# Two turned banks copied before the attention and six within it, with the weight parts made in the state space stage

**Profile.** One profiled execution on the slowest core, in us unless ns is written; L12 is line 12 of the kernel. 1 busy time (PEld: TensorE's weight loads), 2 busy tenths in 40 slices (PEclk: granted clock), 3 DMA queues, 4 the chain that ended last, 5 costly groups with the idle time before them and its releaser, 6 DMA issues. The chain is left out here.

```text
span 675.9 us, 12317 instructions
## 1 busy us (share of the span) xinstructions
PE 478.2 (71%) x3998; PEld 365.0 (54%) x3999; DVE 466.9 (69%) x897; ACT 252.2 (37%) x475; POOL 275.9 (41%) x310
## 2 busy tenths in 40 slices
PE   0014334428899999999998747769838999999910
PEld 0014334325576766667675436547626888888810
DVE  7999975868295866959566147885745777777717
ACT  0212225021525536264463416436733444444300
POOL 0099992463543525345351220321014555555310
PEclk9999568678899999999999958779878999999975
DMA  6200001110202021020211043027441222222119
GB/s 156 73 0 2 0 0 37 38 44 19 63 1 63 1 63 40 23 62 0 62 24 39 0 133 125 1 77 265 129 167 55 77 75 75 77 78 78 54 53 343
DMA packets 29354, 45.17 MB, mean 67 GB/s; under 512 B 4816, under 2 KB 20944, under 8 KB 28816
## 3 DMA queue, kind: packets, MB, share of 16 engines
q1 hardware_dynamic: 22688, 26.23, 14.2%
q0 software_dynamic: 4464, 14.42, 6.3%
q10 hardware_dynamic: 2176, 4.19, 1.7%
HBM read 27.14 MB, written 9.31 MB: 54 GB/s over the span
## 5 line engine op out<-in xcount | busy, mean ns | idle before, releaser
L750 DVE TENSOR_REDUCE at_cm<-at_ps 128x2 f32<-128x512 f32 (+1 forms) x96 | 60.3, 683 | 51.1 <-PE at_ps L929 50.4
L411 PE MATMUL s_ps<-s_a_re,s_zc 128*32 128x64 f32 x512 | 26.2, 304 | 77.9 <-DVE s_a_re L306 60.0
L640 POOL TENSOR_SCALAR_AFFINE_SELECT at_pt<-at_pt 128x512 f32<-128x512 f32 x64 | 42.7, 678 | 61.0 <-ACT at_pt L678 58.8
L678 ACT ACTIVATE at_pt<-at_ps 128x512 f32<-128x512 f32 x96 | 56.0, 601 | 19.6 <-PE at_ps L955 17.2
L1696 POOL DMA_INDIRECT ex_xin<-x_scratch,fetch_i x39 | 37.8, 969 | 57.3 <-SPq L1607 37.3
L411 PEld LDWEIGHTS s_ps<-s_a_re,s_zc 128*32 128x32 f32 x512 | 18.2, 167 | 79.0 <-issue 79.0
L1747 PE MATMUL ex_ps<-w_all,ex_h_hi 128*128 x156 | 59.3, 414 | 0.4 <-issue 0.4
L1702 POOL DMA_INDIRECT y_scratch<-ex_y,place_i x39 | 38.4, 985 | 50.3 <-DVE ex_y L1825 50.3
L623 POOL TENSOR_TENSOR at_m<-at_qk,at_rope 128x256 f32<-128x256 f32 x32 | 33.8, 1076 | 61.1 <-DVE at_qk L758 61.1
L1730 PE MATMUL ex_ps<-w_all,ex_x_hi 128*128 x156 | 49.7, 400 | 1.2 <-DVE ex_x_lo L1800 0.8
L1783 ACT CAST ex_h_hi<-ex_ps 128x512 fp32r<-128x512 f32 x39 | 22.9, 587 | 73.0 <-PE ex_ps L1737 73.0
(11 more groups left out here) (275 smaller groups left out, 1428.1 us busy)
## 6 DMA issues: line engine op xcount, KB each, us to landing
ro_wst<-in_rw SPq DMA_DIRECT2D x16, 512.0 KB, 3.7
at_km<-at_ka SPq DMA_DIRECT2D x32, 128.0 KB, 2.6
at_qm<-at_qc SPq DMA_DIRECT2D x32, 128.0 KB, 2.5
co_y<-y_scratch ACTq DMA_DIRECT2D x8, 512.0 KB, 7.1
x_scratch<-shared_place POOLq DMA_DIRECT2D x4, 512.0 KB, 3.0
shared_place<-in_b_all POOLq DMA_DIRECT2D x1, 2048.0 KB, 7.6
out<-h_all SPq DMA_DIRECT2D x8, 256.0 KB, 5.5
s_c_re<-in_x_t SPq DMA_DIRECT2D x2, 512.0 KB, 7.5
```

What stands on the lines that cost most here:

```text
L411: last = pe.matmul(ps[half][32 * j:32 * j + 32, 64 * q:64 * q + 64], zc[half][:, 4 * q + j, :], a[half][:, 4 * q + j].rearrange("p b l -> ...
L640: g.affine_select(out=d, in_=d, compare_op=ALU.is_ge, fill=0.0, base=0, pattern=[[0, 4], [1, P]], channel_multiplier=-1).then_inc(msk_g, 1)
L678: act.activation(pt[n % 2][:, c * 512:(c + 1) * 512], ps[:, SCORE + u % 4, :], ACT.Exp, scale=1.0 / math.sqrt(HS)).then_inc(ex_a, 1)
L750: v.tensor_reduce(dst, ps[:, SCORE + u % 4].rearrange("p (h k) -> p h k", h=4 if c == 0 else 2), AX_X, ALU.max).then_inc(mx_v, 1)
```

**Timings so far.**

| what | value |
|---|---|
| median of 3 runs | 675.44 us (671.81 to 676.75) |
| profiled execution: time, span | 677.73 us, 675.9 us |
| TensorE busy | 478.2 us (71%) |
| VectorE busy | 466.9 us (69%) |
| ScalarE busy | 252.2 us (37%) |
| GpSimd busy | 275.9 us (41%) |
| last instruction of the state space stage ends | 114.36 us |
| first instruction of the attention starts | 114.65 us |
| first score product starts (L928) | 151.64 us |

**Reference program.**

```python
dA = (1.0 + dtA / 2) / (1.0 - dtA / 2)
V = jnp.exp(jnp.log(dA)[:, :, None] * jnp.arange(L))
h = 2.0 * jnp.einsum('chn,hnl->chl', C * B[None], V).real   # state space stage
h = h + attention(layernorm(h))   # 16 heads of 16, rotary, causal
h = h + experts(layernorm(h))     # shared expert, and 2 of 8 routed ones
```

**Patch.** Two of the eight turned banks are copied at the end of the state space stage, one by VectorE and one by ScalarE; the other six are copied in step -1 of the attention, three by each engine. `w_hi` is made by ScalarE early in the state space stage, as soon as the weights have landed, and `w_lo` by GpSimd at that stage's end, in one instruction each. The memset of `km` waits for the first `xn`. The statistics of sequences 1 to 3 are taken ahead of the first `qkv_out`, those of sequences 4 to 7 and all the aggregates ahead of the second rotation. The PSUM tensor is shared by both phases, and bank n lies at place (n + 5) % 8, so that the banks that wait do not lie where step -1 writes first.

```diff
+def turned_bank(psum, n):
+    return psum[:, (n + 5) % 8, :]
+
+def bank_out(copy, psum, h_all, n, done):
+    half = P // 2
+    bp, g = n // 2, n % 2
+    bank = turned_bank(psum, n)
+    h_tiles = h_all[:, :, g * 128:(g + 1) * 128].rearrange("p (b t) (k l) -> p b k t l", t=2, l=32)
+    for s in range(2):
+        for odd in range(2):
+            src = bank[half * s:half * (s + 1)].rearrange("p (k t o l) -> p k t o l", k=4, t=2, o=2)
+            last = copy(h_tiles[half * odd:half * (odd + 1), 2 * bp + s], src[:, :, :, odd])
+    last.then_inc(done, 1)
...
 # state space stage, ScalarE
+            act.wait_ge(w_landed, 32)
+            act.copy(w_hi[:], w_in[:]).then_inc(w_high, 1)
             top, low = slice(0, HALF), slice(HALF, P)
             act.wait_ge(level, 1)
...
-            for n in range(1, 8, 2):
-                act.wait_ge(tr_done, n + 1)
-                bank_out(act.copy, n, h_a)
+            act.wait_ge(tr_done, 2)
+            bank_out(act.copy, psum, h_all, 1, h_a)
...
 # state space stage, VectorE
-            for n in range(0, 8, 2):
-                v.wait_ge(tr_done, n + 1)
-                bank_out(v.tensor_copy, n, h_v)
+            v.wait_ge(tr_done, 1)
+            bank_out(v.tensor_copy, psum, h_all, 0, h_v)
...
 # state space stage, GpSimd, behind its last chunk
+            g.wait_ge(w_high, 1)
+            g.tensor_tensor(w_lo[:], w_in[:], w_hi[:].bitcast(F32), ALU.subtract).then_inc(w_low, 1)
...
 # attention, GpSimd
-            g.wait_ge(w_high, 1)
-            qkv_cols = slice(0, 3 * DM)
-            g.tensor_tensor(w_lo[:, :, qkv_cols], w_in[:, :, qkv_cols], w_hi[:, :, qkv_cols].bitcast(F32),
-                            ALU.subtract).then_inc(w_low_g, 1)
+            g.wait_ge(xn_done, NT)
             g.memset(km[:].bitcast(F32), 0.0).then_inc(masks, 1)
...
 # attention, ScalarE
-            weights_high(slice(0, 3 * DM))
+            bank_out(act.copy, ps, h_all, 2, h_a)
...
                     act.copy(flat(x_hi[:]), ps[:, WORK, :]).then_inc(xhi_s, 1)
                 if isinstance(b, int) and b < 0:
-                    weights_high(slice(3 * DM, 4 * DM))
+                    bank_out(act.copy, ps, h_all, 4, h_a)
+                    bank_out(act.copy, ps, h_all, 6, h_a)
...
 # attention, VectorE
-            VAR_FIRST = 12
+            VAR_FIRST = 8
...
                                     ALU.subtract).then_inc(xlo_s, 1)
                 if isinstance(b, int) and b < 0:
-                    variances(range(NT, VAR_FIRST))
+                    bank_out(v.tensor_copy, ps, h_all, 5, h_v)
+                    v.wait_ge(h_a, 1)
+                    v.wait_ge(h_v, 1)
+                    link(batch_stats(range(NT, VAR_FIRST)))
...
+                if isinstance(b, int) and b < 0:
+                    bank_out(v.tensor_copy, ps, h_all, 7, h_v)
                 if front:
                     rotate(0)
-                if isinstance(b, int) and b < 0:
-                    variances(range(VAR_FIRST, TILES))
-                    o_cols = slice(3 * DM, 4 * DM)
-                    v.wait_ge(w_high, 2)
-                    v.tensor_tensor(w_lo[:, :, o_cols], w_in[:, :, o_cols], w_hi[:, :, o_cols].bitcast(F32),
-                                    ALU.subtract).then_inc(w_low_v, 1)
...
                 if front:
                     qkv_out(1)
+                if isinstance(b, int) and b < 0:
+                    v.wait_ge(h_a, 3)
+                    v.wait_ge(h_v, 3)
+                    variances(range(NT, TILES), range(VAR_FIRST, TILES))
...
-            variances(range(NT))
+            variances(range(NT), range(NT))
             v.wait_ge(rstd_done, 1)
             normalise(0)
+            bank_out(v.tensor_copy, ps, h_all, 3, h_v)
             steps(v, step)
...
 # attention, TensorE, ahead of the first product with the weights (qkv)
+                    if isinstance(b, int) and b < 0:
+                        pe.wait_ge(h_a, 1)
                     if isinstance(b, int):
-                        pe.wait_ge(w_low_g, 1)
                         pe.wait_ge(const_in, 16 * 6)
```

More of the change, by code:

```diff
@@ L30, with s4d_phase @@
 LN2_LO = math.log(2.0) - LN2_HI
-def s4d_phase(nc, x_t, a_real_t, a_imag_t, b_t, log_dt, ident, w_qkv, w_o, idn, w_in, h_all):
+def turned_bank(psum, n):
[10 more added lines that the diff above has]
+    last.then_inc(done, 1)
+def s4d_phase(nc, x_t, a_real_t, a_imag_t, b_t, log_dt, ident, w_qkv, w_o, idn, w_in, w_hi, w_lo, psum, h_all):
     HALF = P // 2
@@ L71, in s4d_phase @@
         k_sb = sb("s4_k", [P, NB // 2, L1, 2, SEQ // 4])
-        h_sb = sb("s4_h", [P, NB // 2, 4, DM])
-        ps = [ctx.enter_context(nc.psum_tensor(f"s4_ps{i}", [P, 512], F32)) for i in range(8)]
+        ps = [psum[:, i, :] for i in range(8)]
         SUM_BANK, FIN_BANK, P_BANK = 2, 3, 7
@@ L84, in s4d_phase @@
         w_landed = sem("s4_w_landed")
+        w_high = sem("s4_w_high")
+        w_low = sem("s4_w_low")
         dve = sem("s4_dve")
@@ L107, in s4d_phase @@
         block = ctx.enter_context(nc.Block())
[L109 to L117, removed]
         @block.sync
@@ L420, in _ @@
                 for k in range(4):
-                    last = pe.transpose(ps[n][:, 128 * k:128 * k + 128],
+                    last = pe.transpose(turned_bank(psum, n)[:, 128 * k:128 * k + 128],
                                         k_sb[:, bp, 4 * g + k].rearrange("p s q -> p (s q)"), idn[:])
@@ L440, in wait_reuse, with attention_phase @@
         eng.wait_ge(semaphore, value)
-def attention_phase(nc, w_in, b_qkv, b_o, rope, idn, ident_b, mask_b, select_b, h_all, stats2):
+def attention_phase(nc, w_hi, w_lo, ps, b_qkv, b_o, rope, idn, ident_b, mask_b, select_b, h_all, stats2):
     with ExitStack() as ctx:
@@ L459, in attention_phase @@
         bo = sb("at_b_o", [P, DM])
-        w_hi = sb("at_w_hi", [P, KC, 4 * DM], F32R)
-        w_lo = sb("at_w_lo", [P, KC, 4 * DM], F32R)
         xn = sb("at_xn", [P, NT, DM])
@@ L491, in attention_phase @@
         y_lo = sb("at_y_lo", [P, KC, SEQ], F32R)
-        ps = ctx.enter_context(nc.psum_tensor("at_ps", [P, 8, 512], F32))
         const_in = sem("at_const_in")
-        w_high = sem("at_w_high")
-        w_low_g = sem("at_w_low_g")
-        w_low_v = sem("at_w_low_v")
+        h_v = sem("at_h_v")
+        h_a = sem("at_h_a")
         prep = sem("at_prep")
@@ L626, in step @@
                     if isinstance(b, int) and b < 0:
-                        g.wait_ge(mean_var, 3)
+                        g.wait_ge(mean_var, 2)
                         g.tensor_tensor(rstd[:, NT:], vare[:, NT:], mhalf[:, NT:], ALU.pow).then_inc(rstd_done, 1)
@@ L646, in _ @@
         def _(act):
-            def weights_high(cols):
-                act.copy(w_hi[:, :, cols], w_in[:, :, cols]).then_inc(w_high, 1)
-            weights_high(slice(0, 3 * DM))
+            bank_out(act.copy, ps, h_all, 2, h_a)
             def step(b, par, front, back, tail):
@@ L721, in link, with batch_stats, variances @@
                 v.wait_ge(dve, count[0])
-            VAR_FIRST = 12
-            def variances(tiles):
+            VAR_FIRST = 8
+            def batch_stats(tiles):
                 for n in tiles:
                     ins = v.bn_stats(stats[:, n, :], h_all[:, n, :])
-                link(ins)
+                return ins
+            def variances(tiles, new):
+                link(batch_stats(new))
                 for n in tiles:
@@ L974, in step @@
                 if back:
+                    if isinstance(b, int):
+                        pe.wait_ge(h_a, 3)
+                        pe.wait_ge(h_v, 3)
                     pe.wait_ge(hd_q, 2 * b + 2)
@@ L1012, in step @@
                     pe.wait_ge(ylo_s, z + 1)
-                    pe.wait_ge(w_low_v, 1)
                     for t in range(NT):
@@ L1887, in tower_kernel @@
         idn = sb("ident", [P, P])
-        with nc.sbuf_tensor("w_in", [P, KC, 4 * DM], F32) as w_in:
-            s4d_phase(nc, x_t, a_real_t, a_imag_t, b_t, log_dt, ident, w_qkv, w_o, idn, w_in, h_all)
-            attention_phase(nc, w_in, b_qkv, b_o, rope, idn, ident_b, mask_b, select_b,
+        with (nc.sbuf_tensor("w_hi", [P, KC, 4 * DM], F32R) as w_hi, nc.sbuf_tensor("w_lo", [P, KC, 4 * DM], F32R) as w_lo,
+              nc.psum_tensor("psum", [P, 8, 512], F32) as psum):
+            with nc.sbuf_tensor("w_in", [P, KC, 4 * DM], F32) as w_in:
+                s4d_phase(nc, x_t, a_real_t, a_imag_t, b_t, log_dt, ident, w_qkv, w_o, idn, w_in, w_hi, w_lo, psum,
+                          h_all)
+            attention_phase(nc, w_hi, w_lo, psum, b_qkv, b_o, rope, idn, ident_b, mask_b, select_b,
                             h_all, stats)
```

**Effect.** New time over old: 0.9847, so faster.

| what | before | after |
|---|---|---|
| median | 675.04 us (671.81 to 676.75, 4 runs, one more than above) | 663.87 us (660.8 to 667.18, 4 runs) |
| ratio | | 0.9847, 95% interval 0.9807 to 0.9888 |
| profiled execution: time, span | 677.73 us, 675.9 us | 660.8 us, 658.9 us |
| attention's first statistics start | 114.69 us | 110.03 us |
| first product with the weights starts | 127.27 us | 116.64 us |

The kernel is faster by 11.2 us at the median. The spans of the profiled executions lie 17.0 us apart, more than that, because the one after is the fastest of its four and the one before is slower than all of its four. What the change itself did is read from the head of the attention, where the first score product comes 11.76 us earlier.

What follows compares the result with a forecast made beforehand. The prediction took single chains, not an engine's load, as the bound: copies out of the turned banks, then first variances to first scores. 4.0 + 6.4 - 0.9 - 1.0 = 8.5 us gave 667.0 us, range 663.0 to 671.5 us.

Steps and rivals of the forecast that it cites:

- The prediction's term: First `xn` in the attention: with `w_lo` moved earlier and the memset of `km` held back, 6.4 us come off.
- The end of the state space stage: With one bank left to each engine, TensorE's turning, not VectorE's copies, ends the stage, 4.0 us earlier.
- The first rotation: Bank 7's four copies (1.75 us) go ahead of it, where VectorE idled 0.82 us: 0.9 us lost.
- The step that failed: Second rotation: statistics and aggregates (some 4.7 us) ahead of it replace 3.0 us of other work: about 1.0 us lost.
- The feared turn: `km` memset blocks bank 3's copies and `x_lo`: 3.50 us come back, near 670.5 us; chance of within 1%: 0.28.

Runs made afterwards that it cites:

- the altered kernels: Four kernels, each the changed one with one part altered (memset of `km`, bank copies, weight parts, order of statistics): 666.48, 667.81, 670.78 and 665.82 us.

**Why the prediction was right, and where a step of it was not.**

The forecast was 667.0 us with a range of 663.0 to 671.5 us; the median measured is 663.87 us, faster by 1.5%. The forecast gain was 8.5 us, the measured one 11.2 us, so the time lies only 0.9 us inside the fast end of the range.

**Main cause.** The larger part, 6.55 of the 11.76 us by which the first score product comes earlier, is the end of a block between two engines. VectorE's two first normalising instructions took 7.28 us before, beside GpSimd's subtraction for the low weight part (3.41 us) and the memset of the tile for the keys (3.50 us); they took 0.73 us once the subtraction had moved into the state space stage and the memset waited. With only the weight parts put back into the attention and the memset not held back, they took 7.28 us again, the first scores came 7.08 us later (1.24 us of it by TensorE's clock, below), and the kernel took 670.78 us, a ratio to the kernel before of 0.995 where the whole change has 0.9847. With the memset alone beside them they took 3.91 us, and the first scores came 2.36 us later, though that attention had opened 0.58 us sooner. The prediction's term was 6.4 us; 6.55 us were measured.

The Trainium skill, in "SBUF — State Buffer", section "Who interferes with whom", says that GpSimd and VectorE share a pair of SBUF ports, that a `tensor_scalar` can run in a mode that needs it, and that whoever comes first holds it for the whole instruction. The trace agrees: the pair took 0.73 us alone and 3.91 us behind the memset.

**The end of the state space stage** was forecast 4.0 us earlier, at the end of TensorE's turning. The turning did end the stage, at 109.71 us; the end came 4.65 us earlier, because the turning began 0.65 us earlier (106.00 against 106.65 us). With the weight parts taken out of that stage again it began at 105.85 us, so they are not the reason. In two kernels with the same state space stage as the changed one it began at 105.42 and 105.45 us, so executions of the same code differ by nearly as much as these 0.65 us: that part may be chance.

With all eight banks put back into that stage, the attention opened 4.08 us later, the second heads (those of the second tile of 128 positions) were turned 2.77 us later, and the kernel took 667.81 us (ratio 0.9922). So the copies do cost something inside the attention, as forecast: without them VectorE was idle for 0.83 us ahead of the first rotation, and with bank 7's copies there it was not.

The two profiled executions give the lead of the change at each place of the chain:

| what starts | before, us | after, us | earlier by, us |
|---|---|---|---|
| attention's first statistics | 114.69 | 110.03 | 4.66 |
| first product with the weights | 127.27 | 116.64 | 10.63 |
| first `qk` | 131.32 | 120.05 | 11.27 |
| first rotation | 134.38 | 123.95 | 10.43 |
| turning of the first heads | 139.21 | 127.66 | 11.55 |
| turning of the second heads | 144.34 | 132.79 | 11.55 |
| first score product | 151.64 | 139.88 | 11.76 |

**The first rotation** was to lose 0.9 us. It lost 0.84 us, from the lead of 11.27 us at the first `qk` (the first tile's queries and keys) to 10.43 us: the copies of bank 7 ended after GpSimd's part of the rotation, at 123.92 against 123.00 us. Two terms that the sum left out came ahead of it and nearly cancelled, which is luck. After the change the first product with the weights waits for the last load of constants, so the lead shrinks from the 11.20 us at the end of the normalising to 10.63 us. Fewer statistics and no aggregates stand ahead of the first `qk`, which gives 0.64 us back: it starts 3.41 us after the first product, where it started 4.05 us after it.

**The step that failed** is the second rotation. The prediction had about 1.0 us lost there: eight statistics and fourteen aggregates, put at 4.7 us, were to stand ahead of it in place of 3.0 us of other work, with some 0.8 us of VectorE's idle time to take them in. Instead the lead grew from 10.43 us at the first rotation to 10.91 us at the second and 11.76 us at the first score, a gain of 1.3 us. Two things were wrong.

The first is a size. The idle time of 0.81 us went, as assumed, but the statistics and aggregates took 3.9 us (126.21 to 130.10 us), not 4.7 us, and VectorE's own product for that rotation took 0.68 us where it took 1.22 us: it now came ahead of GpSimd's.

The second is the path: the second rotation did not set the chain. Before, GpSimd had done its part of the first heads at 137.51 us, but their turning waited until 139.21 us for the second `v` (the second tile's values), which stood behind four statistics and a weight part; ScalarE's copies of these heads then came ahead of its work on the second rotation, which it took up at 142.52 us although the rotation had ended at 141.70 us. Taking the second `v` first let the turning start 0.10 us after GpSimd's part: 1.6 us less of waiting, against 0.48 us that GpSimd's part now took longer, so that the lead grew from 10.43 to 11.55 us. The two paths are now nearly level: the second rotation ends at 130.79 us and ScalarE takes it up at 130.97 us. With the statistics put ahead of the second `v` again, the turning waited for `v` once more and came 1.72 us later, in an execution whose attention had opened 0.54 us sooner; this is one execution, and its time does not show it.

**The feared turn**, that the memset would block bank 3's copies and the low part of `x` as it blocked the normalising, did not come: 1.73 us for four copies, as in the state space stage, and 0.69 us for the low part, both beside the memset; bank 5's copies, begun within it, took 1.72 us. All of these instructions read PSUM, where the blocked ones read and wrote SBUF; that this is the reason was not tested.

At the first score, then, 11.76 us were gained where the sum had 8.5 us. Of the difference, 2.1 us are the step that failed (1.1 us gained where 1.0 us was to be lost) and 0.66 us the earlier opening of the attention. Another 0.2 us go with TensorE's clock: before the change it fell from 2.4 to 1.2 GHz within the turning of the second heads (mean granted clock 0.80), whose last four turnings took 0.90 us against 0.60 us after it.

Not settled: in three of the altered kernels the first scores carry 1.24 us of TensorE's clock, so what each piece is worth alone does not add up to the whole, and behind the first scores the two profiled executions still differ by 5.2 us (675.9 - 151.64 = 524.3 against 658.9 - 139.88 = 519.0 us). The altered kernels, which do the same work there as the changed one, needed 520.7 to 521.9 us there, so part of it is chance between executions; no experiment was made on it.

**What to carry to other kernels.**

When an instruction of VectorE takes many times its normal duration, look at what GpSimd does in the same microseconds before taking it for work: moving one long GpSimd instruction by a stage and holding another back gave more here (the median rises by 6.9 us without it) than shortening the copies (3.9 us). Work that is put into a pipeline's idle time is not free, and the place matters: find which engine's first wait ends last, and keep long optional work behind what that engine waits for. When a stage is shortened, ask which load was hidden behind it.

**What the runs showed of the hardware that was not expected.**

- VectorE did not get in between two long GpSimd instructions: the first of the two normalising instructions took 6.97 us, lasting through the subtraction and the memset that followed it, in the kernel before, and the pair again took 7.28 us with the weight parts put back. It did get in elsewhere: at sequence 1 after the change the first of the pair took 2.78 us and ended 0.15 us behind the memset of `qm`, and the second took 1.34 us beside the addition that followed on GpSimd.
- Who comes first decides who waits. VectorE's product for the rotation took 1.07 to 1.29 us beside a running GpSimd product and 0.68 us when it came first; GpSimd's subtraction for the heads then took 1.07 to 1.20 us instead of 0.72 us. The section of the Trainium skill named above, "Who interferes with whom" in "SBUF — State Buffer", says the same of instructions with two SBUF inputs beside a GpSimd instruction that reads SBUF.
- TensorE's clock at the twelve turnings of the second heads was at 2.4 GHz after the change and at 1.2 GHz in three of the four altered kernels, which cost 1.24 us on the way to the first scores. The engine had been idle for 2.3 to 2.5 us just before in all of these kernels, so that idle time alone does not decide the level. One execution of each was profiled, so whether a kernel always gets the same level is open.
